# A decoder layer whose shared expert's last pieces move behind the routed experts, with a tail spread over three engines

## The diff under test

The nine pieces leave the rounds and run after the last expert, with their gating. `first` lays a group's first halves over that group's own columns of `xT`, so each group's reads wait only for its own pieces and gating; `second` has a place for each of the eight groups. The halves are added by VectorE for groups 0 and 5, by GpSimd for 1 to 4, and by TensorE for 6 and 7 (a product with the identity into the same bank). Sums, moments and scaling work in place in `first`, without the ring `y`. Two small VectorE operations a group become two on GpSimd. ScalarE issues the stores; VectorE scales the last two rows of the last group, which are stored by themselves.

```diff
@@ -1510,12 +1510,14 @@
     CONSTS = 14 + E
     AHEAD = 8
     ROUND = 4
-    SECONDS = 3
     SENDS = 4
     MORE = 6
     RING = RAWS - 1 + MORE
     UPS = 4
-    IN_EXPERTS = 15
+    AT_FIRST = 15
+
+    BY_VECTOR, BY_TENSOR = (0, 5), (6, 7)
+    BY_GPSIMD = (1, 2, 3, 4)
 
     with ExitStack() as ctx:
         def sb(name, shape, dt=F32):
...
@@ -1564,20 +1567,25 @@
         send_at = sb("send_at", [P, E], mybir.dt.uint32)
 
 
-
         x_ex = routing[:, :, :, :].rearrange("p n t e -> p (n t e)").rearrange("p (n d) -> p n d", d=DIM)
-        y = routing[:, :, :, :].rearrange("p n t e -> p (n t e)").rearrange("p (r n d) -> p r n d", r=ROUND, d=DIM)
-        second = carried[:, WALL:WALL + SECONDS * GROUP * DIM].rearrange("p (r n d) -> p r n d", r=SECONDS, d=DIM)
+        some_second = carried[:, WALL:WALL + 3 * GROUP * DIM].rearrange("p (r n d) -> p r n d", r=3, d=DIM)
+        more_second = more[:, :, :].rearrange("p n w -> p (n w)")[:, 0:5 * GROUP * DIM] \
+            .rearrange("p (r n d) -> p r n d", r=5, d=DIM)
         y_slot = sb("y_slot", [P, SENDS, DIM])
         xT_ex = sb("xT_ex", [P, 2, KC, P])
         h_ex = sb("h_ex", [P, 2, 2, P])
 
 
-        first = xT.rearrange("p c t -> p (c t)").rearrange("p (g n d) -> p g n d", g=GROUPS, d=DIM)
+        first = xT.rearrange("p c (g n d) -> p g c n d", g=GROUPS, d=DIM)
         stats = sb("stats", [P, 4, 6])
         mean_var = sb("mean_var", [P, 2, 4, 2])
+        var_eps = sb("var_eps", [P, 4])
+        neg_mean = sb("neg_mean", [P, 4])
         rstd = sb("rstd", [P, 2, 4])
         shift = sb("shift", [P, 2, 4])
+
+        def second(g):
+            return some_second[:, g, :, :] if g < 3 else more_second[:, g - 3, :, :]
 
         banks = ctx.enter_context(nc.psum_tensor("m_banks", [P, 8, 512], F32))
         COUNT, PLAN = 6, 5
...
...
@@ -1662,22 +1672,15 @@
                 if e >= RING:
                     sp.wait_ge(ex_down, e - RING + 1)
                 sp.dma_start(weights(slot(e)), packed[e, :, :]).then_inc(w_landed[e // 3 % 3], 16)
-            sp.wait_ge(up_filled, 3 * GROUPS)
-            sp.wait_ge(h_done, 2 * GROUPS)
             for n in range(2):
                 sp.wait_ge(sent[n], 16 * E // 2)
             for g in range(GROUPS):
-                if g >= SECONDS:
-                    sp.wait_ge(halves_added, g - SECONDS + 1)
-                sp.dma_start(first[:, g, :, :], halves[0, g, :, :, :]).then_inc(back_in[g % SECONDS], 16)
-                sp.dma_start(second[:, g % SECONDS, :, :], halves[1, g, :, :, :]).then_inc(back_in[g % SECONDS], 16)
-            for g in range(GROUPS):
-                sp.wait_ge(y_done, GROUP * (g + 1))
-                if g >= 2:
-                    sp.wait_ge(out_stored[g % 2], 16 * (g // 2))
-                sp.dma_start(out_groups[g, :, :, :], y[:, g % ROUND, :, :]).then_inc(out_stored[g % 2], 16)
-            for n in range(2):
-                sp.wait_ge(out_stored[n], 16 * GROUPS // 2)
+
+                sp.wait_ge(up_filled, 3 * (g + 1))
+                sp.wait_ge(h_done, 2 * (g + 1))
+                sp.dma_start(first[:, g, :, :, :], halves[0, g, :, :, :].rearrange("p (c n) d -> p c n d", c=2)).then_inc(back_in[g], 16)
+                sp.dma_start(second(g), halves[1, g, :, :, :]).then_inc(back_in[g], 16)
+            sp.wait_ge(out_stored, 16 * (GROUPS + 1))
 
         @block.gpsimd
         def _(pool):
...
@@ -1766,22 +1769,26 @@
                     fetch(e + AHEAD)
 
             def add_halves(g):
-                pool.wait_ge(back_in[g % SECONDS], 32 * (g // SECONDS + 1))
-                pool.tensor_tensor(first[:, g, :, :], first[:, g, :, :], second[:, g % SECONDS, :, :], ALU.add) \
-                    .then_inc(halves_added, 1)
-
-            add_halves(0)
-            add_halves(1)
+                pool.wait_ge(back_in[g], 32)
+                pool.tensor_tensor(first[:, g, :, :, :], first[:, g, :, :, :],
+                                   second(g).rearrange("p (c n) d -> p c n d", c=2), ALU.add).then_inc(halves_added, 1)
+
+            add_halves(BY_GPSIMD[0])
+            add_halves(BY_GPSIMD[1])
             for g in range(GROUPS):
                 i = g % 2
-                pool.wait_ge(moments_done, 3 * (g + 1))
+                pool.wait_ge(moments_done, g + 1)
                 if g >= 2:
                     pool.wait_ge(y_done, GROUP * (g - 1))
-                pool.tensor_tensor(rstd[:, i, :], mean_var[:, i, :, 1], power[:, :], ALU.pow).then_inc(rstd_done, 1)
-                pool.wait_ge(rstd_done, 2 * g + 1)
-                pool.tensor_tensor(shift[:, i, :], mean_var[:, i, :, 0], rstd[:, i, :], ALU.mult).then_inc(rstd_done, 1)
-                if g + 2 < GROUPS:
-                    add_halves(g + 2)
+                pool.tensor_tensor(var_eps[:, :], mean_var[:, i, :, 1], eps[:, :], ALU.add).then_inc(rstd_done, 1)
+                pool.tensor_tensor(neg_mean[:, :], mean_var[:, i, :, 0], minus[:, :], ALU.mult).then_inc(rstd_done, 1)
+                pool.wait_ge(rstd_done, 4 * g + 2)
+                pool.tensor_tensor(rstd[:, i, :], var_eps[:, :], power[:, :], ALU.pow).then_inc(rstd_done, 1)
+                pool.wait_ge(rstd_done, 4 * g + 3)
+                pool.tensor_tensor(shift[:, i, :], neg_mean[:, :], rstd[:, i, :], ALU.mult).then_inc(rstd_done, 1)
+                pool.wait_ge(rstd_done, 4 * g + 4)
+                if g + 2 < len(BY_GPSIMD):
+                    add_halves(BY_GPSIMD[g + 2])
 
         @block.tensor
         def _(pe):
@@ -1802,9 +1809,13 @@
                     if g >= ROUND:
                         pe.wait_ge(all_added, 2 * (g - ROUND) + i + 1)
                     for k in range(2):
+                        dst = down_bank(g, i)[:, k * DIM:(k + 1) * DIM]
                         for c in range(2):
-                            last = pe.matmul(down_bank(g, i)[:, k * DIM:(k + 1) * DIM], h_tiles[:, c, g, 2 * i + k, :],
-                                             w_down(0)[:, c, :], start=(c == 0), stop=(c == 1))
+                            last = pe.matmul(dst, h_tiles[:, c, g, 2 * i + k, :], w_down(0)[:, c, :],
+                                             start=(c == 0), stop=(c == 1 and g not in BY_TENSOR))
+                        if g in BY_TENSOR:
+                            pe.wait_ge(back_in[g], 32)
+                            last = pe.matmul(dst, ident[:, :], second(g)[:, 2 * i + k, :], start=False, stop=True)
                     last.then_inc(y_filled, 1)
 
             def count():
@@ -1870,23 +1881,23 @@
                 up(q)
             for c in range(2 * CHUNKS):
                 plan_chunk(c)
-            for q in range(13, IN_EXPERTS):
+            for q in range(13, AT_FIRST):
                 up(q)
-            q = IN_EXPERTS
             turn_x(0)
             for m in range(E):
                 if m + 1 < E:
                     turn_x(m + 1)
                 expert_up(m)
-                if q < 3 * GROUPS:
-                    up(q)
-                    q += 1
                 if m >= 1:
                     expert_down(m - 1)
             expert_down(E - 1)
+            for q in range(AT_FIRST, 3 * GROUPS):
+                up(q)
             pe.wait_ge(h_cleared, 2)
-            pe.wait_ge(h_done, 2 * GROUPS)
+
+            pe.wait_ge(up_read, 4 * GROUPS)
             for g in range(GROUPS):
+                pe.wait_ge(h_done, 2 * (g + 1))
                 if g == 2:
 
                     pe.wait_ge(y_copied, E)
@@ -1940,28 +1951,33 @@
             nc.scalar.activation(plan[:, :, :], banks[:, PLAN, 0:FIELDS * E], ACT.Copy).then_inc(route_act, 1)
             read_rest(4)
 
-
             act.wait_ge(targets_done, 3)
             copy_x(0)
             for m in range(E):
                 if m + 1 < E:
                     copy_x(m + 1)
                 gate_expert(m)
-                g, j = (IN_EXPERTS + m) // 3, (IN_EXPERTS + m) % 3
-                if g < GROUPS and j == 0:
-                    gate_main(g)
-                if g < GROUPS and j == 2:
-                    read_rest(g)
                 if m >= 1:
                     copy_y(m - 1)
             copy_y(E - 1)
+            for g in range(AT_FIRST // 3, GROUPS):
+                gate_main(g)
+                read_rest(g)
 
             for g in range(GROUPS):
-                act.wait_ge(rstd_done, 2 * g + 2)
-                for n in range(GROUP):
-                    row = y[:, g % ROUND, n, :]
+                act.wait_ge(rstd_done, 4 * g + 4)
+
+                mine = GROUP if g + 1 < GROUPS else GROUP // 2
+                for n in range(mine):
+                    row = first[:, g, n // 2, n % 2, :]
                     nc.scalar.activation(row, row, ACT.Identity, bias=shift[:, g % 2, n:n + 1],
                                          scale=rstd[:, g % 2, n:n + 1]).then_inc(y_done, 1)
+                act.wait_ge(y_done, GROUP * g + mine)
+                act.dma_start(out_groups[g, :, 0:mine, :].rearrange("p (c n) d -> p c n d", n=2),
```

(56 more changed lines are left out.)

## The program it belongs to

```python
# x: (4096, 256); E = 16 experts, K = 2, I = 176, CAP = 128
scores = jnp.sqrt(jax.nn.softplus(xt @ gate_w.T))
_, idx = jax.lax.top_k(scores + gate_b, K)
w = jnp.take_along_axis(scores, idx, axis=1)
w = w / jnp.sum(w, axis=1, keepdims=True)
...
g = jnp.einsum('ecd,eid->eci', buf, W1)
u = jnp.einsum('ecd,eid->eci', buf, W3)
out = jnp.einsum('eci,edi->ecd', jax.nn.silu(g) * u, W2)
y_pairs = out[e, posc] * (w.reshape(-1) * valid)[:, None]
y = y_pairs.reshape(T, K, D).sum(axis=1)
shared = (jax.nn.silu(xt @ Ws1.T) * (xt @ Ws3.T)) @ Ws2.T
x = _layernorm(y + shared)
```

## Baseline

| | |
|---|---|
| median of 3 runs | 1556.28 us (1554.49 to 1556.94) |
| the profiled execution's own time | 1557.15 us |
| its span | 1555.3 us |
| PE busy | 1475.1 us (95%) |
| DVE busy | 932.0 us (60%) |
| ACT busy | 805.2 us (52%) |
| POOL busy | 364.4 us (23%) |
| granted TensorE clock, mean | 0.971 |

### Its profile

How to read it: one execution, slowest core, us unless ns; L and a number is a source line. 1 busy time by engine, 2 the same in 40 slices (tenths; PEclk the granted TensorE clock), 3 DMA queues, 4 the chain that set the end, 5 groups by cost and what they waited for, 6 DMA issues and landing times. The chain is left out here.

```text
span 1555.3 us, 38529 instructions
## 1 busy us (share of the span) xinstructions
PE 1475.1 (95%) x15044; PEld 1406.3 (90%) x15044; DVE 932.0 (60%) x1723; ACT 805.2 (52%) x1414; POOL 364.4 (23%) x391
## 2 busy tenths in 40 slices
PE   7999999999999999999999999679999999978992
PEld 5999999999999999999999999659999999955782
DVE  4555555545546546555555555418888888868225
ACT  4565456545545645644654554325665666542423
POOL 1110110110101111101101101014444444334555
PEclk9999999999999999999999999869999999988996
DMA  6101101011011011011011010373222222150765
GB/s 218 54 1 50 29 20 48 8 41 48 0 48 48 0 48 48 0 48 42 6 48 32 16 42 18 79 192 76 76 74 74 74 74 65 51 195 24 183 158 201
DMA packets 102288, 99.62 MB, mean 64 GB/s; under 512 B 27104, under 2 KB 95456, under 8 KB 102240
## 3 DMA queue, kind: packets, MB, share of 16 engines
q1 hardware_dynamic: 99168, 94.75, 21.1%
q0 software_dynamic: 3072, 4.20, 1.7%
HBM read 74.46 MB, written 34.21 MB: 70 GB/s over the span
## 5 line engine op out<-in xcount | busy, mean ns | idle before, releaser
L624 DVE TENSOR_TENSOR a_mix_lo<-a_ps_mix,a_mix_hi 128x512 fp32r<-128x512 f32 x256 | 174.2, 691 | 222.7 <-ACT a_mix_hi L503 222.5
L428 PE MATMUL a_ps_qk<-a_xT_hi,a_wqk_hi 128*128 128x256 f32 x1024 | 297.7, 291 | 2.1 <-POOL a_xT_lo L298 2.0
L428 PE MATMUL a_ps_qk<-a_xT_hi,a_wqk_lo 128*128 128x256 f32 x1024 | 289.4, 283 | 0.0
L428 PE MATMUL a_ps_qk<-a_xT_lo,a_wqk_hi 128*128 128x256 f32 x1024 | 289.0, 282 | 0.0
L384 PE MATMUL a_ps_out<-a_wvo,a_mix_lo 128*128 128x256 f32 x1024 | 285.9, 279 | 0.0
L382 PE MATMUL a_ps_out<-a_wvo,a_mix_hi 128*128 128x256 f32 x1024 | 285.9, 279 | 0.0
L383 PE MATMUL a_ps_out<-a_wvo,a_mix_hi 128*128 128x256 f32 x1024 | 285.5, 279 | 0.0
L475 ACT ACTIVATE carried<-a_ps_qk 128x512 f32<-128x512 f32 x256 | 152.7, 596 | 256.0 <-PE a_ps_qk L428 254.1
L503 ACT ACTIVATE a_mix_hi<-a_ps_mix 128x512 fp32r<-128x512 f32 x256 | 148.7, 593 | 174.8 <-PE a_ps_mix L368 174.1
L306 POOL TENSOR_TENSOR a_x_hl<-carried,a_x_hl 64x1024 fp32r<-64x1024 f32 x32 | 77.1, 2409 | 535.5 <-ACT a_x_hl L517 535.4
L428 PEld LDWEIGHTS a_ps_qk<-a_xT_hi,a_wqk_hi 128*128 128x128 f32 x1024 | 195.4, 191 | 4.6 <-issue 2.3
(11 more groups left out here) (249 smaller groups left out, 3207.3 us busy)
## 6 DMA issues: line engine op xcount, KB each, us to landing
carried<-x SPq DMA_DIRECT2D x32, 256.0 KB, 4.2
m_more<-packed SPq DMA_DIRECT2D x10, 640.0 KB, 6.0
carried<-packed SPq DMA_DIRECT2D x7, 640.0 KB, 4.8
a_xT_raw<-xT SPq DMA_DIRECT2D x16, 256.0 KB, 2.8
a_y_and_res<-x SPq DMA_DIRECT2D x16, 256.0 KB, 2.9
x<-a_y_and_res SPq DMA_DIRECT2D x16, 256.0 KB, 2.2
l_x_nat<-x SPq DMA_DIRECT2D x16, 256.0 KB, 2.9
l_x_res<-x SPq DMA_DIRECT2D x16, 256.0 KB, 3.2
```

Of the source, the lines that this page charges most:

```text
L428: last = pe.matmul(dst, w, v[:, c, :], start=(n == 0), stop=(n == 3 * KC - 1))
L624: dve.tensor_tensor(lo, src, hi, ALU.subtract).then_inc(mix_lo_done, 1)
```

## Measured

Run time stayed within half a per cent, down by 0.31%.

The changed kernel takes 1552.48 us (median of 11 runs, 1549.77 to 1554.45) against 1556.94 us of the kernel before (11 runs, 1554.49 to 1560.15): a ratio of 0.9969, with a 95% interval of 0.9961 to 0.9977. That is faster by 0.3%, and 6.5 us above the predicted 1546, just inside the range's upper end of 1553. The gain is 4.5 us, where ten were forecast.

A forecast was written before the change was run, and what follows sets the result against it. From the experts on, TensorE and the sends were taken to bound the kernel. Rounds end about 11 us earlier, the part behind stays at 58.7 us; ten taken as gain, so 1546 us, range 1540 to 1553.

The forecast's parts named there:

- the rounds would end 11 us earlier: Expert rounds: TensorE ends the experts about 11 us earlier, 7.6 from eight early rounds and 3.4 ahead of the first send.
- the early rounds' pace: Eight early expert rounds come every 3.2 instead of 4.14 us, as GpSimd issues a send and a fetch per expert.
- The prediction's own rival: Early rounds, paced by sends in crowded DMA engines, stay at 4.1 us; about 1559 us in all, chance of slower 0.05.
- The part behind the experts: From TensorE's last expert to the span's end: 58.7 us, as much as before.
- The pieces: Behind the experts: the nine moved shared pieces take 15.5 us of TensorE.
- the wait for the last bank: Behind the pieces: TensorE waits about 2 us until ScalarE has read the last bank.
- the down products: In the tail on TensorE: 128 take 29.3 us, and 16 that add second choices of two groups 3.7.
- The last group: End of the tail: the last group's sums, statistics, deviation, scaling and store take about 8.2 us.
- TensorE, not VectorE, bounds this tail: In the tail: VectorE needs about 3.1 us a group without the pieces, and is not the limit.
- the lost store wait: In the tail: a wait of 8.4 us on a store goes, with late reads and small VectorE operations, while the pieces come.

## Looking back

### Why the prediction was wrong

**The main cause of what was measured.** The gain comes from one wait that the new tail takes away, and the moved pieces give some of it back. In the kernel before, VectorE stood 9.1 us in the middle of the tail until the store of a ring slot had landed. The kernel before with its sums made in place, and nothing else changed, took 1549.83 us, a ratio of 0.9945 (0.9929 to 0.9962). The whole new tail without the moved pieces measured 0.9946 (0.9923 to 0.9968), so the additions spread over three engines and the fewer VectorE operations gave no net gain to be seen beside it; the new tail alone has a wait of 4.3 us of its own, on TensorE, which may hide a small one. The moved pieces alone measured 1.0048 (1.0029 to 1.0067), 6 to 7.5 us slower, and both parts together 0.9969: about 4.5 us gained of some 8.5.

**That the rounds would end 11 us earlier: this step failed.** I had put 3.4 us of it ahead of the first send, 7.6 on the eight rounds behind that, at 3.2 us each, and nothing on the later ones. The experts ended 7.9 us earlier: 3.0, 4.6 and 0.2. I took the early rounds' pace, 3.2 us, from how fast GpSimd can issue a send after a fetch. The first four sends did come at 3.2 us. But from expert 4 on the copy of expert m waits until send m - 2 has landed, and with the rounds closer together seven weight loads of 640 KB fall into a shorter stretch (issued within 20.7 us, where it was 25.2). The sends on the critical chain then took 5.1 to 6.7 us instead of 3.8, and TensorE once stood idle for 4 us and ran the next 3 us at a granted clock of 0.50. Eight rounds took 28.4 us; I had put 25.6. Two runs show it from two sides. With the copy waiting for send m - 4, eight rounds took 25.5 us, the later ones sped up as well, and the kernel took 1546.52 us (0.9923). Without the seven loads the sends issued from 1455 to 1470 us landed after 3.8 us (median) instead of 5.8, eight rounds took 25.5 us too, and the kernel 1549.80 us (0.9950). Beside the same loads the sends of the kernel before had taken 4.8 us, and the longer rounds had hidden it: there ScalarE waited for a send only once up to 1480 us, for 0.8 us. The Trainium skill, in "DMA: Bandwidth & Descriptors", section "Issuing engines are not separate DMA queues", says that DMAs started by different engines run on the same 16 DMA engines and interleave; the traces agree: sends issued by GpSimd took 6.7 us beside SyncE's loads and 3.8 us without them.

**The prediction's own rival: half right.** The rival said that sends in crowded DMA engines would keep the rounds at 4.1 us. They came at 3.5 us on average, between the two. The cause it named was the real one, and I had given it too little weight: it belonged in the likeliest case, as a smaller gain.

**The part behind the experts.** I had put it at 58.7 us, as long as before; it was 59.8. The pieces took 15.45 us (I had put 15.5), the wait for the last bank 1.97 us (2), the down products 32.65 us (33.0). The last group took 9.7 us from TensorE's end, where I had put 8.2; up to the end of VectorE's moments of its last half it was 3.7 us. The step that TensorE, not VectorE, bounds this tail held. With the reads of all groups held back until the pieces were gated, the first sum came 5.2 us later behind the experts and the tail ended 0.8 us later.

**What was called the gain.** The terms behind the experts were nearly right, but the account was read the wrong way. I let the lost store wait cancel against the pieces, and called the rounds the gain. With the new tail the moved pieces make the part behind the experts 10.5 us longer and return 7.9 us in the rounds, in the profiles with and without them; with the old tail it is 12.1 and 6.5. That is a loss for them either way, and only the store wait makes the change faster. The test was in my own terms: summed alone, the tail without the wait of 8.4 us comes out near 1548 (measured: 1549.78), and the move (15.5 and 2 us behind the experts, 11 us off the rounds) 6.5 us slower than before.

**The rest.** In the two profiles the mixture is 6.5 us shorter, the medians differ by 4.5. The prediction's terms give a span of 1544.6 us, and the changed kernel's profile has 1551.2: of these 6.6 us the rounds are 3.1, the part behind the experts 1.1, and 2.4 stand in the attentions ahead, the same code, which ended that much later. Over eight profiles the mixture began at 1389.1 to 1391.0 us in the three with the old tail and at 1391.1 to 1393.7 in the five with the new one. From 1340 to 1390 the granted clock was 0.92 to 0.95 in the first and 0.87 to 0.90 in the second, and from the start of the attention's last products with its rows of x (`l_x_nat`, L1044) to the mixture it took 48.9 to 50.2 us in the first and 51.6 to 52.0 in the second. One profile of each is little, and no run tested it. Whether it belongs to the change stays open.

### What to carry to other kernels

Work between two waits can cost less where it stands than its own length: the pieces fill 15.5 us of TensorE, and taking them out gave back 6.5 to 7.9. Move it only after asking what its time hid, here sends in flight. A wait for a buffer's reader should name that reader: with four slots, waiting for the send two back cost 6 to 7 us. And price each half of a change alone, since one half can pay for the other's loss.

### What the runs showed of the hardware

- An indirect send of 128 rows that adds in DRAM landed after 3.8 us (median of the sixteen; 3.7 to 4.9) with no weight loads about. Of the sends issued from 1455 to 1470 us, beside loads of 640 KB, the median was 4.8 us in the kernel before, 5.8 in the changed one and 7.2 with the wait four back, and the slowest took 5.6, 7.3 and 7.8.
- After a gap of 4.0 us in a busy stretch TensorE's granted clock stood at 0.50 for about 3 us, and in the run with the new tail alone, after a wait of 4.3 us, for over 5. A gap of 2 us, ahead of the down products, left it at 1.00.
- Where GpSimd and VectorE both read two operands from SBUF, one stretched. The timeline of the changed kernel:

```profile
1507.04 2.34 POOL L1773 TENSOR_TENSOR x2T<-x2T,carried 128x1024 f32<-128x1024 f32 x1 [11.24 <-DMA carried<-summed]
...
1508.78 1.15 DVE L1987 TENSOR_TENSOR m_h_sh<-x2T,m_h_sh 128x512 f32<-128x512 f32 x1 [3.86 <-ACT x2T L1918]
...
1510.17 3.73 POOL L1773 TENSOR_TENSOR x2T<-x2T,carried 128x1024 f32<-128x1024 f32 x1 [0.79 <-DMA carried<-summed]
...
1510.46 1.21 DVE L2096 TENSOR_TENSOR x2T<-x2T,carried 128x1024 f32<-128x1024 f32 x1
```

VectorE's product took 1.15 us beside a GpSimd addition and 0.69 alone, GpSimd's addition 3.73 us beside two VectorE operations and 2.34 to 2.37 in its three others. The Trainium skill, in "SBUF — State Buffer", section "Who interferes with whom", says that only the port pair that VectorE and GpSimd share makes them contend, and as an exclusive lock; these rows agree, as in each pair one operation stretched and the other did not. No cost of it shows in this kernel: TensorE, which bounds the tail, runs without a gap from 1508.85 to 1541.5 us.
